# Stages ahead of the expert loop per half of the tokens, interleaved, with the f1 norm from a Gram matrix

### What does this kernel compute?

```python
def plin(x, w, b):      return expmap0(logmap0(x)  w + b)
# attention block (D = 128, 16 heads of 8, FF = 512)
sh_msa, sc_msa, g_msa, sh_mlp, sc_mlp, g_mlp = split(t_emb  w_ada + b_ada, 6)
xn = layer_norm(logmap0(x));  xm = expmap0(xn * (1 + sc_msa) + sh_msa)
q, k, v = (_to_heads(plin(xm, w, b)) for w, b in ...)      # norms per row and per head
attn = softmax(qt  kt.T / sqrt(HD));  out_h = expmap0(attn  vt)
attn_out = plin(_from_heads(out_h), w_o, b_o)
x = mobius_add(x, expmap0(g_msa * logmap0(attn_out)))
xm = expmap0(layer_norm(logmap0(x)) * (1 + sc_mlp) + sh_mlp)
ff = plin(plin(xm, w_f1, b_f1), w_f2, b_f2)
x = mobius_add(x, expmap0(g_mlp * logmap0(ff)))
# routing: sigmoid(x  gate_w.T); top 4 of 8 groups, top 8 experts, weights normalised
# adapter: h = gelu(layer_norm(ada_emb)  W1 + bias1); a1, b1, a2, b2 = split(h  W2 + bias2)
```

### What was edited?

All stages from the q/k/v projection to the routing are written per half of the tokens (4 tiles); the q and k parts are made per batch. Behind the attention, a fixed list gives the order in which parts of the two halves and small "fill" jobs follow each other on TensorE, ScalarE and VectorE; the first half's output projection is issued beside the last attention groups. The f1 row norm is computed from the Gram matrix of w_f1 (`y = u^T G`, then the sum of `y * u`), so the 1024 x 512 product goes. The gates are made for 4 rows, stored to DRAM and read back broadcast. The adapter's low-rank product is 8 accumulating matmuls of 512 columns in place of 32 narrow ones. Head outputs are normalised straight from PSUM, the value product uses one PSUM bank in place of two, and the squares and products of the Moebius sum move from ScalarE, GpSimd and whole-array operations to one VectorE operation per tile with an accumulator.

```diff
-        F1_BANKS = (7, 2, 3, 0, 1, 6)
-        WV_SPLIT = (2, 4)
+        WITH_GROUP = {6: ((0, 0.05),), 7: ((0, 0.4),), 8: ((0, 0.9),), 10: ((0, 1.05),), 11: ((0, 1.4),),
+                      12: ((0, 1.9),), 13: ((0, 2.9),), 14: ((1, 0.05), (0, 3.0)), 15: ((1, 0.9), (0, 3.1))}
+        BEHIND = (("half", 1, 1.9), ("half", 0, 3.9), ("half", 1, 2.9), ("half", 0, 4.3), ("fill", "cond"),
...
+                  ("half", 0, END), ("half", 1, END))
 # SyncE
+            sp.wait_ge(sem("grow_ready"), 1)
+            sp.dma_start(cw_dram[0:1, :].rearrange("a (b n) -> (a b) n", b=B), grow[:, :])\
+                .then_inc(sem("grow_stored"), 16)
...
+            sp.wait_ge(sem("grow_stored"), 16)
+            load(gatef, cw_dram[0:1, :].to_broadcast([P, TOK]), "ld_gates")
             load(w2, a["L1_cond_W2"], "ld_w2")
 # TensorE
-            for b in range(B):
-                for g, part in enumerate((G1, G2)):
...
-                    T.matmul(dst, condT[:, b:b + 1].to_broadcast([P, P]), w_ada[:, c], start=True, stop=False)
-                    m = T.matmul(dst, ones[0:1, :], b_ada[:, c], start=False, stop=True)
+            for k in range(KF):
+                T.matmul(PS[:, 1, 0:2 * D + 1], FW[:, k, 0:D], FW[:, k, :], start=(k == 0), stop=(k == KF - 1))
...
             def values(grp):
...
-                if grp >= 2:
-                    pe.wait_ge(sem("oT_copied"), grp - 1)
+                if grp >= 1:
+                    pe.wait_ge(sem("oT_copied"), grp)
                 for kt in range(TB):
                     for j in range(4):
-                        m = T.matmul(PS[32 * j:32 * j + 32, 5 + grp % 2, 0:S],
+                        m = T.matmul(PS[32 * j:32 * j + 32, 5, 0:S],
...
-            for k in range(4):
-                for r in range(R):
-                    m = T.matmul(PS[:, 3, :].rearrange("p (k b r) -> p k b r", k=4, b=B)[:, k, :, r],
-                                 w2v[:, k, :, r], hcT[:, :], start=True, stop=True)
+                    for r in range(R):
+                        T.matmul(PS[:, 5, :].rearrange("p (k d) -> p k d", k=4), SS[:, r * P:(r + 1) * P], w2v[:, :, :, r],
+                                 start=(r == 0), stop=False, skip_group_check=True)
...
-                T.matmul(PS[:, F1_BANKS[t % len(F1_BANKS)], :], uT[:, t * P:(t + 1) * P], w_f1[:, :],
-                         start=True, stop=True).then_inc(sem("f1_mm"), 1)
+                T.matmul(PS[:, xb, :], gram, uT[:, cols(n)], start=True, stop=True).then_inc(sem("y_mm"), 1)
+                yield 10
+                pe.wait_ge(sem("z_ready"), n + 1)
+                for t in range(HT):
+                    m = T.matmul(PS[:, yb, 8 + t:9 + t], SQ[:, TOK + (HT * n + t) * P:TOK + (HT * n + t + 1) * P],
+                                 ones[:, 0:1], start=True, stop=True)
...
+            for item in BEHIND:
+                if item[0] == "fill":
+                    fill(item[1])
+                else:
+                    halves[item[1]].to(item[2])
 # VectorE
-                tell(V.tensor_tensor(by_batch(wv), by_batch(ar), gate_of(k), ALU.mult), "wv_ready", k + 1)
-                n = WV_SPLIT[k]
-                others = SQ[:, TOK + n * D:2 * TOK].rearrange("p (t d) -> p t d", d=D)
-                step(V.tensor_tensor(others, wv[:, n:NT, :], wv[:, n:NT, :], ALU.mult))
-                go(V.tensor_reduce(s[:, 19, n:NT], others, X, ALU.add))
+            def gyro_sums(k, n):
+                s, src = st, (xt, x1c)[k]
+                for t in range(HT * n, HT * n + HT):
+                    go(V.scalar_tensor_tensor(SQt[:, 1, t, :], wvc[:, t, :], 1.0, wvc[:, t, :], ALU.mult, ALU.mult,
+                                              accum_out=s[:, 19, t:t + 1]))
+                for t in range(HT * n, HT * n + HT):
+                    go(V.scalar_tensor_tensor(SQt[:, 2, t, :], src[:, t, :], 1.0, wvc[:, t, :], ALU.mult, ALU.mult,
+                                              accum_out=s[:, 17, t:t + 1]))
...
-                rsqrt(s[:, 20:22, :], s[:, 18:20, :], s[:, 32:34, :])
+                rsqrt(s[:, 20:22, c], s[:, 18:20, c], s[:, 32:34, c])      # c = half(n)
...
-                V.scalar_tensor_tensor(f1[:, t, :], PS[:, F1_BANKS[t % len(F1_BANKS)], :], st[:, 14, t:t + 1],
-                                       b_f1[:, :], ALU.mult, ALU.add).then_inc(sem("f1_raw"), 1)
+                        V.tensor_tensor(SQ[:, TOK + n * HALF:TOK + (n + 1) * HALF], PS[:, xb, :], uT[:, cols(n)],
+                                        ALU.mult).then_inc(sem("z_ready"), 1)
...
             for grp in range(NGRP):
+                if grp == 0:
+                    row_clamp(1)
+                    qkv_row(4)
+                    qkv_row(5)
...
+                elif grp == 2:
+                    head_sums(4)
+                    head_sums(5)
+                elif grp == 3:
+                    head_sums(6)
+                    head_sums(7)
+                    head_factors(1, 0)
+                elif grp == 4:
+                    head_factors(1, 1)
```

More of the change, by code:

```diff
@@ L195, in program @@
         cT = sb("cT", [P, B])
[L196 to L203, removed]
+        down_e, up_e = eff[:, 0, :, :], eff[:, 1, :, :]
         gateF = BIG1[:, 0, 0:MI * TOK].rearrange("p (m n) -> p m n", m=MI)
@@ L247, in program, with half, batch @@
         W = HT * NH
[L249 to L254, removed]
+        W2 = TB * NH
+        HR = 3 * (W + HT)
+        NU = NH // 2
+        NGRP = B * NU // 2
+        def half(n):
+            return slice(HT * n, HT * n + HT)
+        def batch(b):
+            return slice(TB * b, TB * b + TB)
@@ L255, in qk_parts, with cols @@
+        def cols(n):
+            return slice(n * HALF, (n + 1) * HALF)
+        def qk_parts(b, k):
+            v = qkv[:, k, batch(b), :].rearrange("p t (h d) -> p (t h) d", d=HD).unsqueeze(2)\
+                .to_broadcast([P, W2, 2, HD])
+            parts = qkh[:, b % 2, k].rearrange("p t h c d -> p (t h) c d")
             return (v, parts[:, :, 0:2, :], parts[:, :, 2:4, :]) if k == 0 else \
                 (v, parts[:, :, 0:4:2, :], parts[:, :, 1:4:2, :])
[L258 to L269, removed]
+        def head_values(k, first, count):
+            n, t = first // HT, first % HT
+            f = nh[:, 1, n * HR + k * W + t * NH:n * HR + k * W + (t + count) * NH].unsqueeze(2)\
+                .to_broadcast([P, count * NH, HD])
+            return qkv[:, k, first:first + count, :].rearrange("p t (h d) -> p (t h) d", d=HD), f
@@ L272, in up_banks, with __init__, to @@
+        class Walk:
+            def __init__(self, parts):
+                self.parts = parts
+                self.at = next(parts, END + 1)
+            def to(self, label):
+                while self.at <= label:
+                    self.at = next(self.parts, END + 1)
         def up_banks(m):
@@ L404, in _ @@
                 pool.wait_ge(sem("wq_steps"), 3 * k + 3)
[L406 to L411, removed]
+            pool.wait_ge(sem("eff_copied"), 4)
+            pool.wait_ge(sem("bup_ready"), 2)
+            for e, base in ((down_e, base_down), (up_e, base_upT)):
+                G.tensor_tensor(e, e, base[:, :].unsqueeze(1).to_broadcast([P, B, D]), ALU.add)\
+                    .then_inc(sem("eff_ready"), 1)
             def split_low(p, j):
@@ L471, in row_norms @@
[L471 to L488, removed]
-                T.matmul(PS[:, QKV_BANKS[t % 4], 0:3 * D], uT[:, t * P:(t + 1) * P],
+            row = PS[0:B, 4, 0:2 * D].rearrange("b (g n) -> b g n", g=2)
@@ new lines, in _ @@
+            transposed(u, "u_ready", 8, 1, 1, "u1T_mm")
+            pe.wait_ge(sem("ld_qkv"), 96)
+            pe.wait_ge(sem("grow_ready"), 1)
+            pe.wait_ge(sem("uT_ready"), 1)
+            qkv_tile(0)
+            pe.wait_ge(sem("squ_ready"), 1)
+            pe.wait_ge(sem("ada_ready"), 1)
+            row_norms(0, NU_BANKS[0], 0, "nu_mm")
+            qkv_tile(1)
+            pe.wait_ge(sem("uT_ready"), 2)
+            qkv_tile(2)
+            qkv_tile(3)
+            pe.wait_ge(sem("squ_second"), 1)
@@ L565, in _ @@
+            halves = [Walk(half_parts(n)) for n in range(2)]
+            pe.wait_ge(sem("qkv_raw"), HT)
+            pe.wait_ge(sem("nu_read"), 1)
+            for p in range(2 * TB):
+                qk_transposes(p)
+            pe.wait_ge(sem("gf_ready"), 1)
             for grp in range(NGRP):
                 scores(2 * grp)
-                if grp == 0:
-                    pe.wait_ge(sem("gates_ready"), 2)
                 scores(2 * grp + 1)
-                if grp + 4 < NGRP:
-                    qk_transposes(grp + 4)
+                if grp == 1:
+                    for t in (6, 7):
+                        pe.wait_ge(sem("qkv_raw"), t - 1)
+                        qkv_tile(t)
+                for p in QKT.get(grp, ()):
+                    qk_transposes(p)
@@ new lines, in _ @@
+            for t in range(HT):
+                row_squares(t)
+            act.wait_ge(sem("foldT_mm"), 1)
```

(153 more changed lines are left out.)

1127 lines of the change are left out of this document (562 added, 565 removed).

### Where does the old version spend its time?

How to read it: one execution, slowest core, us unless ns; L and a number is a source line. 1 busy time by engine, 2 the same in 40 slices (tenths; PEclk the granted TensorE clock), 3 DMA queues, 4 the chain that set the end, 5 groups by cost and what they waited for, 6 DMA issues and landing times.

```text
span 373.7 us, 5506 instructions
## 1 busy us (share of the span) xinstructions
PE 301.3 (81%) x1516; PEld 223.4 (60%) x1516; DVE 293.6 (79%) x737; ACT 204.3 (55%) x389; POOL 69.2 (19%) x67
## 2 busy tenths in 40 slices
PE   4879689997799981296999999999999997692036
PEld 4545455654699831153788888888888884430025
DVE  4859948666799688869699999989898985558991
ACT  3222467885283257562666676666666663349820
POOL 6000549100030003201023222223222240000100
PEclk9976559999565696569799999999999999888558
DMA  5700000002300003000499778677767700000001
GB/s 146 204 1 2 0 0 2 3 3 58 168 0 3 0 0 85 1 0 2 114 227 206 181 185 177 165 185 179 166 158 190 171 2 0 0 0 0 0 1 58
DMA packets 34083, 28.42 MB, mean 76 GB/s; under 512 B 20419, under 2 KB 29647, under 8 KB 33936
## 3 DMA queue, kind: packets, MB, share of 16 engines
q1 hardware_dynamic: 34064, 28.19, 31.5%
HBM read 27.39 MB, written 0.79 MB: 75 GB/s over the span
## 4 chain that ended last, share of the span: by engine, by line
PE 59%; DVE 32%; ACT 4%; issue 3%; DMA 1%; DVEq 0%; ACTq 0%
PE PS L695 34%; PE PS L536 3%; PE PS L489 3%; PE PS L508 2%; DVE pmax L1635 2%; PE PS L809 2%; PE PS L523 2%; PE PS L794 2%; PE PS L739 1%; DVE BIG L1481 1%; PE PS L468 1%; PE PS L586 1%; ACT pexp L896 1%; DMA xt<-in_x_dram 1%; DVE BIG L1295 1%
## 5 line engine op out<-in xcount | busy, mean ns | idle before, releaser
L695 PE MATMUL PS<-hTs,wsplit 128*128 128x512 f32 x384 | 99.1, 394 | 0.0
L695 PEld LDWEIGHTS PS<-hTs,wsplit 128*128 128x128 f32 x384 | 72.0, 188 | 18.2 <-issue 0.8
L973 ACT ACTIVATE SQ<-PS 128x512 f32<-128x512 f32 (+1 forms) x66 | 39.4, 597 | 36.6 <-PE PS L695 34.4
L695 PE MATMUL PS<-qkT,wsplit 128*128 128x512 f32 x192 | 55.4, 398 | 1.1 <-DVE qkT L1587 1.0
L417 POOL TENSOR_TENSOR wsplit<-BIG,wsplit 128x384 fp32r<-128x384 f32 x32 | 32.9, 1029 | 122.1 <-ACT wsplit L1003 116.0
L1505 DVE TENSOR_TENSOR PS<-SQ,PS 128x512 f32<-128x512 f32 x62 | 42.9, 693 | 7.5 <-PE PS L695 7.3
L980 ACT ACTIVATE qkT<-PS 128x512 fp32r<-128x512 f32 x62 | 37.1, 598 | 14.9 <-DVE PS L1593 14.6
L1587 DVE TENSOR_TENSOR qkT<-PS,qkT 128x512 fp32r<-128x512 f32 x62 | 42.6, 687 | 2.4 <-ACT qkT L980 0.7
L1593 DVE TENSOR_TENSOR PS<-PS,BIG 128x512 f32<-128x512 f32 x62 | 42.8, 690 | 0.0
L695 PEld LDWEIGHTS PS<-qkT,wsplit 128*128 128x128 f32 x192 | 35.9, 188 | 10.3 <-DVE qkT L1587 2.1
L896 ACT ACTIVATE pexp<-PS 128x1024 f32<-128x1024 f32 x32 | 31.0, 1021 | 12.4 <-PE PS L523 12.3
(11 more groups left out here) (332 smaller groups left out, 514.0 us busy)
## 6 DMA issues: line engine op xcount, KB each, us to landing
BIG<-cw_dram SPq DMA_DIRECT2D x60, 256.0 KB, 3.9
BIG<-in_L_cond_W_dram SPq DMA_DIRECT2D x1, 2048.0 KB, 8.6
BIG<-in_L_ffn_We_gate_dram SPq DMA_DIRECT2D x32, 64.0 KB, 3.3
BIG<-in_L_ffn_We_up_dram SPq DMA_DIRECT2D x32, 64.0 KB, 3.0
BIG<-in_L_ffn_We_down_dram SPq DMA_DIRECT2D x32, 64.0 KB, 2.8
xt<-in_x_dram SPq DMA_DIRECT2D x1, 512.0 KB, 4.0
w_f<-in_L_cond_w_f_dram SPq DMA_DIRECT2D x2, 256.0 KB, 4.2
out_dram<-pexp SPq DMA_DIRECT2D x2, 256.0 KB, 2.4
```

The costliest lines, as they stand in the source:

```text
L695: m = T.matmul(dst, w[:, cw_, 0:n], x[:, cx, :], start=(start and i == 0), stop=(stop and i == 2), skip_group_check=skip)
L973: A.activation(sil[0:m, par, :], PS[0:m, par, :], ACT.Silu).then_inc(sem("silu_done"), 1)
```

### How fast was the old version?

| what | value |
|---|---|
| median of 3 runs | 374.27 us (373.23 to 375.04) |
| profiled execution | 375.54 us, span 373.7 us |
| TensorE busy | 301.3 us (81%), granted clock 0.836 |
| VectorE busy | 293.6 us (79%), 737 instructions |
| ScalarE busy | 204.3 us (55%) |
| GpSimd busy | 69.2 us (19%) |
| DMA | 28.42 MB, mean 76 GB/s |
| chain that ended last | TensorE 59%, VectorE 32%, ScalarE 4%, issue 3% |

### What was expected?

Ahead of the expert loop it took VectorE as the bound, except in the attention groups (TensorE and ScalarE). 374.3 - 12 (earlier first scores) + 4 (attention stretch) + 12 (behind the attention) = 378 us, between 367 and 388.

### Faster or slower?

The kernel now needs 4.9% more time.

The changed kernel takes 392.27 us (median of 4 runs, 391.38 to 394.02) against 374.46 us for the kernel before: ratio 1.0486, 95% interval 1.0437 to 1.0534. It is slower by 18 us. The medians differ by 2 us more, because the profiled execution of the changed kernel was its fastest and that of the kernel before was slower than its median.

A forecast was written before the change was run, and what follows sets the result against it.

The forecast's parts named there:

- First scores 12 us earlier: Ahead of the attention: only half the tokens and batch 0's parts come first, so first scores near 36 us, 12 earlier.
- I give that 4 us of stretch: In the attention groups: second half's rows, norms, factors, two projection matmuls and first half's output projection lengthen them 4 us.
- Plus 12 us behind the attention: Behind the attention: halved statistics, squares and products, Gram product and routing, less f1 rows and filled waits, add 12 us.
- The price of the halved statistics: Behind the attention: about 105 small operations, priced regardless of length, are each issued twice: 18 us more, plus 3 of gaps.
- the count of the prediction: Behind the attention: gyro sums, hyperbolic norm and clamps hold about 105 small VectorE operations, each now issued twice.
- 11 us for waits that the other half's work would fill: Behind the attention: the other half's work fills VectorE waits, minus 9 us, and 2 more in routing.
- The low-rank product and the gates: Wide low-rank product and gates through DRAM take TensorE work away, but little of it ended a VectorE wait.

### Why the prediction had the direction right and the time wrong

**The outcome and its main causes.** Two things of like size make the change slower. The first was not foreseen: what the change starts earlier it loses again, nearly twice over, inside the attention. The first scores come at 36.65 us in place of 47.97, but the attention takes 65.3 us in place of 44.3. The second was foreseen: the small statistics behind the attention are issued twice. With that alone, put into the kernel before, the stretch behind the attention grew by 16.0 us and the kernel took 391.0 us. In the changed kernel this stretch is only 9.4 us longer, because most of the head outputs have moved out of it into the attention.

The attention was rebuilt step by step. With the second half's rows and factors put back ahead of it, it took 57.3 us; with the head outputs taken out of it too, 53.1 us; with the q and k parts of the later batches also made several groups earlier and transposed one tile per group, 44.28 us, the value before the change. So of the 21.0 us, 12.2 are work that was put between the groups, and 8.8 are parts made on demand by four engines in turn, with two transposes one after the other through one PSUM bank. The 8.8 us were found with the other two moves undone; unpairing the transposes in the changed kernel itself was not tried. Repairing the attention does not repair the time: that last kernel took 392.4 us, because the stretch behind its attention was 19.1 us longer than before.

**First scores 12 us earlier: right.** Measured 11.3 us. The halving that the prediction reasoned from gives 9.0 us of it: with the second half's rows, sums and factors put back ahead of the attention the first scores came at 45.65 us. The other 2.3 us come from other parts of the change, and which was not tried.

**"I give that 4 us of stretch": the step that failed.** The prediction saw that the second half's rows and factors (about 9 us of VectorE work by its own count), two projection products and the first half's output projection move among the groups, and gave that 4 us with no row behind the number, as if the groups had room for the rest: VectorE was busy in 27.8 of their 44.3 us. The stretch measured 21.0 us. Room on the engine is the wrong measure for two reasons. First, every group is a ring: TensorE's product, VectorE's copy, TensorE's transpose, VectorE's reading, with ScalarE's exponentials beside it. Each engine works through its program in order, so an operation put ahead of the copy can delay the ring, while the free time lies elsewhere. Moving the second half's rows and factors out of the groups, 8.0 us of VectorE work with two projection products that held TensorE for 2.9 us, shortened them by 8.0 us, although VectorE was idle for 22 of 65 us. The head outputs were cheaper, 4.4 us for 10.0 us of work. Second, the prediction never looked at what "per batch" does to the order: when the q and k parts are made and how their transposes are paired. It had no term for that, and it was 8.8 us. The head outputs had no term either.

**So the early start was worth nothing by itself.** With only the second half's rows and factors put back ahead of the attention the time was 392.0 us against 392.3 us: first scores 9.0 us later, attention 8.0 us shorter.

**Plus 12 us behind the attention: near by luck.** Measured 9.4 us. The price of the halved statistics was right in kind: halving only them, in the kernel before, added 105 instructions, the count of the prediction, and 16.0 us of length, where 21 us had been reckoned (18 for the operations and 3 for gaps). But the prediction took off 11 us for waits that the other half's work would fill, and these were hardly filled: VectorE's idle time in the stretch is 13.8 us, against 15.4 us before and 17.0 us with the statistics alone halved, so 1.5 to 3.1 us. What made up for that had no term in the sum: the head outputs. With all of them behind the attention the stretch was 106.0 us, 18.7 us longer than before and 9.3 us longer than in the changed kernel (4.5 us of VectorE work of these the kernel before too had beside its groups). So the halving of the statistics costs more than the interleaving behind the attention gives back.

The fixed price is also what the Trainium skill states, in VectorE: DVE Perf Modes, section The TRN2 errata: a fixed cost per instruction, with (N+151)/0.96 ns given for a float32 add of two tensors of N elements, measured there at 512 and 2048 elements. An estimate from that formula of the Trainium skill for 4, 8 and 16 elements is 161, 166 and 174 ns; the traces, for another float32 operation on two operands (scalar_tensor_tensor), have 162, 167 and 176, so they agree.

**The low-rank product and the gates.** The prediction said that they take TensorE work away but end hardly any VectorE wait. The gates do: their products ahead of the first scores took 10.8 us of TensorE and now take 2.0. The low-rank product does not: 15.0 us in place of 15.3, and that at a higher granted clock (0.97 against 0.60). Neither was tried alone.

**A gain that was not foreseen.** The expert loop and adapter are 3.6 us shorter (145.30 to 141.66 us). It made the error smaller, not larger. Its cause was not tested; the last section has what the traces show of it.

**The sum.** Predicted -12 + 4 + 12 = +4 us; measured -11.3 + 21.0 + 9.4 - 3.6 + 0.3 = +15.8 us of span (rounded terms). Seventeen us of error sit in the one term of the attention, and 5 us came back in the others. In medians, the kernel took 392.3 us where 378 were predicted.

### What carries over to other kernels?

Where engines pass small pieces around in a ring, the engine's share of free time does not price work moved into it; what counts is how much of it lies ahead of the piece that the ring waits for; check it in the order of the program, and check also that what the ring consumes is made some groups ahead and one piece at a time. Before splitting a stage in halves, count the operations whose price does not depend on their length: each costs its full price again (0.15 us here), and the waits that are really filled must be larger than their sum (here 3 us at most, of 15). A part of such a change can still be good by itself, as the head outputs among the groups were (4.4 us of attention for 9.3 us behind it), so time the parts one by one.

### What did the runs show of the hardware that was not expected?

The wide low-rank product takes as long as the narrow ones, at a much higher clock. By line and shape, TensorE of the changed kernel, and then of the kernel before:

```profile
L712 PE MATMUL PS<-BIG,SS 128*128 128x512 f32 x16 | 15.0, 1109 | 0.0
```

```profile
L629 PE MATMUL PS<-hcT,BIG 128*128 128x4 f32 x64 | 15.3, 377 | 0.0
```

32 products of 4 columns (64 entries in the trace) take 15.3 us, in step with their weight loads (64 of 335 ns, also 15.3 us); 8 products of 512 columns (16 entries) take 15.0 us. The granted clock was 0.60 while the narrow ones ran and 0.97 while the wide ones did, and one weight load took 335 ns and 209 ns. Scaled by these clocks, the narrow products would have taken about 9.5 us at 0.97; that is an estimate from these numbers, and no run shows it. So the widening saved no TensorE time, and at a like clock it probably costs some.

The same matmuls of the expert loop run slightly faster in the changed kernel. TensorE by line and shape in the loop and the adapter, kernel before, then the changed one:

```profile
L695 PE MATMUL PS<-qkT,wsplit 128*128 128x512 f32 x192 | 55.4, 398 | 1.1 <-DVE qkT L1587 1.0
```

```profile
L769 PE MATMUL PS<-qkT,R 128*128 128x512 f32 x192 | 54.1, 391 | 1.4 <-DVE qkT L1764 1.4
```

The weights lie in another SBUF buffer, the adapter's last weights are made ahead of the loop in place of behind it, and the granted clock is 1.00 against 0.98 to 0.99 over the stretch; which of these it is was not tried. But over 30 us in the middle of the loop the granted clock was 1.00 in both, and TensorE still recorded fewer products in the kernel before, here first, than in the changed one:

```profile
220.00:250.00 30.00, 30.00 (x131) 24.30 (x131) 27.88 (x45) 20.13 (x37) 8.00 (x8) 1.00 0.78 178
```

```profile
250.00:280.00 30.00, 30.00 (x134) 24.86 (x133) 28.67 (x47) 20.77 (x39) 8.12 (x8) 1.00 0.78 184
```

From 220 to 300 us the mean product took 393 to 397 ns in the kernel before and 389 ns in the changed one. So the granted clock is not what separates them there. The kernel before with only the statistics halved, which keeps the old buffers, kept the old length too, from the first mixed product to the first scale of the last block: 143.59 against 143.41 us, where the changed kernel has 139.00.
